# The recurrence of a fused two-layer kernel as one straight program of eighteen periods

## The chip, the cores and the metric

The kernel runs on one core of one Trainium2 chip. The metric is the device time of one execution in microseconds (us). A core has five engines with a queue of their own: PE (TensorE, matrix products), DVE (VectorE), ACT (ScalarE), POOL (GpSimd) and SP (SyncE, which here only issues transfers). They meet through semaphores: an instruction adds to one when it ends, and another engine's queue stops at a wait until the number is reached.

## The reference, cut to what matters

Layer 0 is a linear attention and a ternary feed-forward. Layer 1 adds two things to its input: an RWKV-7 recurrence over time and a transformer block with softmax attention and a mixture of 8 experts. The part of the kernel that is changed computes the two loops below at the same time, and nothing of the rest.

```python
def step(S, inp):                       # 1024 steps for each of 8 sequences, 4 heads of 64 x 64
    rt, dt, kt, vt, at, bt = inp
    sa = einsum('bhij,bhj->bhi', S, at)
    S = S * dt[:, :, None, :] + sa[..., None] * bt[:, :, None, :] + vt[..., None] * kt[:, :, None, :]
    return S, einsum('bhij,bhj->bhi', S, rt)
# then a norm per head, a bonus term, a gate g and  y * g @ w_output.T
...
# experts: e in 0..7, 2048 rows of 256 each
hmid = gelu(einsum('ecd,edf->ecf', exp_in, W1) + b1[:, None, :], approximate=False)
exp_out = einsum('ecf,efd->ecd', hmid, W2) + b2[:, None, :]
```

## The kernel before, in words

The program is a row of stages (layer 0, inputs of layer 1, softmax attention, routing, inputs of the recurrence, the recurrence, the combination). A stage's work stands in a `pr.body()`: a block in which each engine has its own instruction list. A block ends with a meeting of all five engines (line 68 in the profile's numbering); then POOL clears all 72 semaphores of the program (line 73) and the engines meet again (line 70).

The recurrence (function `recurrence`) turns 8192 rows into 16 groups of 512 rows (`GT`), two groups to a sequence. Each group is split into chunks of 32 time steps, and passes through three parts in three successive periods: the **front** (the decays and the products inside a chunk, at five levels; `diagonal`, `level`, `picked`, `scaled`), the **middle** (the inverse of the chunk's triangle by repeated squaring, then the chunk's map of the state; `inverse`, `solve`, `seen`, `own`, `maps`) and the **back** (the state carried through the 16 chunks one after the other, then read, normed, gated, projected and added to `x1`; `state`, `read_state`, `turned_y`, `outputs`). So period k works on the front of group k, the middle of group k - 1 and the back of group k - 2 at once: 18 periods for 16 groups. A period is a hand-written order of 22 ticks, and in each tick an engine takes its piece of each part.

Between these pieces lies the work of the experts, one expert to two periods, in 136 steps (`expert_places`): `turn` (transpose 256 rows, line 1495), `up` (two matmuls into one bank, line 1503, and a GELU on ACT, line 1590) and `down` (line 1510). Its places begin with tick 1 of the first period of a pair and stop a few ticks ahead of the end of the second.

`two_periods(n_, front, middle, back, ahead, e, more)` writes two periods, 0 and 1, as one body. Buffers in two copies (`ats`, `tms`, `rps`, `ys`, `vms`, `dls`) are chosen by the period's number in the pair. It is called for the first pair, then inside a loop on the engines (`nc.Fori`, line 1883) for six pairs, then for the eighth pair, and for a last pair that only finishes groups 14 and 15. So all semaphores start from zero in each pair, and all DMA addresses in the loop hang on the loop's register.

What SP does at the edges matters here. Its list for a pair begins with the load of the first 256 expert rows (`ex`, line 1185) and of the values `vm` for the next group (line 1111); each period with a back part begins with the loads of `tok` and `x1` (lines 1191, 1192) and ends with

```python
sp.wait_ge(s("out_ready"), 2 * (z + 1))
sp.dma_start(rows(io["s_sum"], n_ + k - 2, GT), x1[:, :, :]).then_inc(s("stored"), 16)
sp.wait_ge(s("stored"), 16 * (z + 1))
```

so that SP stays there until the store of `x1` (line 1217) has landed. At the end of the pair it also waits for the channels of the next group (line 1096), its values and the next expert's weights (lines 1101 to 1107).

At the start of a period DVE sets the state (line 1756, a memset, in the first period of a pair; line 1759, a copy, in the second) and then makes the transposes of `prepared` (lines 1736, 1737). The first PE instruction of a period is the state product of chunk 0 (line 1448). ACT first takes the exponential of the decays (line 1601). The last DVE instruction of a period is the addition into `x1` (line 1844), the last of PE the maps of the fourth quarter of the group (line 1430).

Of the kernel before, what the change touches and what calls it, by code (L numbers as in the profile page):

```python
# [24 lines left out]
P = 128  # L25
B, S, D = 8, 1024, 256
N = B * S
DC = D // P
G = 4
# [1014 lines left out]
def recurrence(pr, io, c):  # L1044
# [6 lines left out]
    with ExitStack() as ctx:  # L1051
# [119 lines left out]
        def two_periods(n_, front, middle, back, ahead, e, more):  # L1171

            fronts = [None if not front[k] else sum(front[:k]) for k in range(2)]
            middles = [None if not middle[k] else sum(middle[:k]) for k in range(2)]
            backs = [None if not back[k] else sum(back[:k]) for k in range(2)]

            def earlier(runs, k):

                return k == 1 and runs[0] is not None

            with pr.body() as (block, s):
                @block.sync
                def _(sp):
                    if e is not None:
                        sp.dma_start(ex[:, :, :], rows(io["s_ei"], e * EG, ET)).then_inc(s("ex_here"), 16)
                    if middle[1]:
                        load_values(sp, s, 0, n_, "v_here0")
                    for k in range(2):
                        x, z = fronts[k], backs[k]
                        if z is not None:  # L1190
                            sp.dma_start(tok[:, :, :].rearrange("p g n -> p (g n)"), io["s_tok"][bass.ds((n_ + k - 2) * P, P), :]).then_inc(s("tok_here"), 16)
                            sp.dma_start(x1[:, :, :], rows(io["s_base"], n_ + k - 2, GT)).then_inc(s("x1_here"), 16)
                        for tick in range(TICKS):
                            if x is not None and tick == RT_TICK + 1 and (k == 0 or ahead):
                                sp.wait_ge(s("tm_made"), 3 * (x + 1))
                                sp.wait_ge(s("rt_ready"), x + 1)
                                load_channels(sp, s, n_ + k + 1)
                            for place in range(PLACES):
                                what, g, f = places.get((k, tick, place), (None, 0, 0)) if e is not None else (None, 0, 0)
                                if what == "turn" and g + 1 < EG:  # L1200
                                    sp.wait_ge(s("ex_turned"), g + 1)
                                    sp.dma_start(ex[:, :, :], rows(io["s_ei"], e * EG + g + 1, ET)).then_inc(s("ex_here"), 16)
                                if what == "up" and more and (g, f) == (EG - 1, FC - 1):
                                    sp.wait_ge(s("eht_ready"), EG * FC)
                                    load_first_weights(sp, s, e + 1)
                                if what == "down" and f == FC - 1:
                                    sp.wait_ge(s("ey_ready"), g + 1)
                                    sp.dma_start(rows(io["s_eo"], e * EG + g, ET), ey[:, :, :]).then_inc(s("ey_stored"), 16)
                                    if more and g == EG - 1:
                                        load_second_weights(sp, s, e + 1)  # L1210
                        if k == 0 and front[1]:
                            if middles[0] is not None:
                                sp.wait_ge(s("mc_made"), G)
                            load_values(sp, s, 1, n_ + 1, "v_here1")
                        if z is not None:
                            sp.wait_ge(s("out_ready"), 2 * (z + 1))
                            sp.dma_start(rows(io["s_sum"], n_ + k - 2, GT), x1[:, :, :]).then_inc(s("stored"), 16)
                            sp.wait_ge(s("stored"), 16 * (z + 1))
                    if middle[1]:
                        sp.wait_ge(s("v_here0"), 16)  # L1220
                    if front[1]:
                        sp.wait_ge(s("v_here1"), 16)
                    if ahead:
                        sp.wait_ge(s("ch_here"), 160)
                    if more:
                        sp.wait_ge(s("expert_here"), 64)
                    if e is not None:
                        sp.wait_ge(s("ey_stored"), 16 * EG)

                @block.tensor  # L1230
                def _(pe):
                    def diagonal(k, x, r):

                        if k == 1 and r == 0 and earlier(fronts, k):
                            pe.wait_ge(s("ch_here"), 80)
# [64 lines left out]
                    def inverse(k, y, step, pair):  # L1300

                        at, vm = ats[1 - k], vms[1 - k]
                        if step == 0:
# [3 lines left out]
                            if k == 1:  # L1307
                                pe.wait_ge(s("v_here0"), 16)
# [19 lines left out]
                        if step == 0:  # L1328
                            if pair:
                                pe.wait_ge(s("xq_ready"), 2 * y + 1)  # L1330
                            elif earlier(backs, k):
                                pe.wait_ge(s("out_ready"), 2 * (backs[0] + 1))
# [19 lines left out]
                    def solve(k, y, pair):  # L1352
# [4 lines left out]
                        else:  # L1357
                            pe.wait_ge(s("powers_read"), 8 * (y + 1))
                            if earlier(fronts, k):
                                pe.wait_ge(s("aq_ready"), 4 * (fronts[0] + 1))  # L1360
# [8 lines left out]
                    def seen(k, y):  # L1369

                        at = ats[1 - k]
# [13 lines left out]
                    def own(k, y, pair):  # L1385

                        at, vm = ats[1 - k], vms[1 - k]
# [14 lines left out]
                    def maps(k, y, u):  # L1402

                        tm, vm = tms[1 - k], vms[1 - k]
# [31 lines left out]
                    def state(k, z, t):  # L1436

                        u, q = t // QN, t % QN
                        if t == 0:
                            if z:  # L1440
                                pe.wait_ge(s("out_ready"), 2 * z)
                            if earlier(middles, k):
                                pe.wait_ge(s("mt_ready"), G * (middles[0] + 1))
# [8 lines left out]
                    def read_state(k, z):  # L1452

                        rp = rps[k]
                        pe.wait_ge(s("st_ready"), (NCH + 1) * (z + 1))
                        if earlier(middles, k):
                            pe.wait_ge(s("rp_ready"), 2 * (middles[0] + 1))
# [10 lines left out]
                    def turned_y(k, z):  # L1468

                        pe.wait_ge(s("gated"), z + 1)  # L1470
                        for i in range(DC):
                            for u in range(G):
                                mm = pe.transpose(ps[6 + i][:, u * P:(u + 1) * P], ys[k][:, u, i * P:(i + 1) * P], c["ident"][:, :])
# [1380 lines left out]
```

## Time and profile before

| | us |
|---|---|
| median of 3 runs | 6335.75 |
| lowest, highest | 6330.96, 6345.93 |
| profiled execution, its own time | 6333.28 |
| span of that execution | 6331.6 |

| engine | busy us | share of the span |
|---|---|---|
| PE, matmuls | 5023.4 | 79% |
| PE, weight loads | 3346.1 | 53% |
| DVE | 3141.8 | 50% |
| ACT | 2033.7 | 32% |
| POOL | 1005.9 | 16% |

Times are counted from the start of the span. The recurrence runs from about 3574 to 6077 us. An engine named with q (SPq) is its queue, which issues transfers. "PEclk" is the clock granted to TensorE: 1.0 is 2.4 GHz, 0.5 is 1.2 GHz. A number in brackets at the end of a timeline row is the time for which the engine stood idle before it, and what it waited for; "issue" is a wait for nothing that the profile shows.

### The profile page before, as it was taken

The numbers are of one execution on the slowest core, as the hardware profiler recorded it, in microseconds if no ns is written. First come the engines' busy times: TensorE is split into PE (matmuls) and PEld (weight loads), VectorE is DVE, ScalarE is ACT, GpSimd is POOL, SyncE is SP. The second block draws the span as 40 slices with busy tenths as digits, with TensorE's granted clock in tenths as the row PEclk, the third lists the DMA queues.
The fourth block names the chain that finished last, engine by engine and source line by source line (L and its number), as shares of the span: only waits on it lengthen the run. The fifth ranks groups of instructions, "written<-read, shape, count | busy, mean of one in ns | idle before, by whom it ended". The sixth has DMA issues, their size and how long they took to land. (4 is left out here: it accounts for less than half of the span.)

```text
span 6331.6 us, 168965 instructions
## 1 busy us (share of the span) xinstructions
PE 5023.4 (79%) x75718; PEld 3346.1 (53%) x75718; DVE 3141.8 (50%) x5955; ACT 2033.7 (32%) x3811; POOL 1005.9 (16%) x890
## 2 busy tenths in 40 slices
PE   7799966488888888639998789898989798989710
PEld 5566644233343333634444667676767676767610
DVE  5545568666666664456665334343434343434222
ACT  2211223245555556105665222222222222222100
POOL 1022323100000000215454000000000000000153
PEclk8899988689999999768998989898989898989755
DMA  2222234544444442732443211111111111111058
GB/s 89 87 70 71 66 117 140 157 102 62 62 63 62 63 62 39 193 108 105 155 166 145 77 61 53 61 53 61 53 61 53 60 53 61 53 60 53 20 108 122
DMA packets 473719, 523.16 MB, mean 83 GB/s; under 512 B 112736, under 2 KB 420896, under 8 KB 466848
## 3 DMA queue, kind: packets, MB, share of 16 engines
q1 hardware_dynamic: 435744, 453.51, 27.2%
q0 software_dynamic: 12288, 33.57, 3.2%
q10 hardware_dynamic: 24960, 25.17, 1.2%
q8 instruction: 605, 9.91, 0.7%
q14 instruction: 122, 1.00, 0.1%
HBM read 284.48 MB, written 226.89 MB: 81 GB/s over the span
## 5 line engine op out<-in xcount | busy, mean ns | idle before, releaser
L2409 DVE TENSOR_REDUCE m_part<-m_banks 128x2 f32<-128x1024 f32 (+3 forms) x768 | 702.8, 952 | 436.1 <-PE m_banks L2310 363.3
L2386 ACT ACTIVATE m_pt<-m_banks 128x512 f32<-128x512 f32 (+3 forms) x1536 | 650.2, 493 | 533.5 <-PE m_banks L2333 279.5
L1590 ACT ACTIVATE q_eht<-q_bank,q_b 128x256 f32<-128x256 f32 x512 | 243.3, 475 | 1157.0 <-PE q_bank L1503 1157.0
L1503 PE MATMUL q_bank<-q_ext,q_w 128*128 128x256 f32 x2048 | 588.7, 412 | 14.9 <-ACT q_eht L1590 12.0
L1510 PE MATMUL q_bank<-q_w,q_eht 128*128 128x256 f32 x2048 | 572.6, 404 | 13.4 <-DVE q_ey L1820 13.1
L2306 PE MATMUL m_banks<-m_kt,m_qt 96*128 96x512 bf16 (+3 forms) x1536 | 402.7, 347 | 206.9 <-DMA m_kt<-s_kt 182.5
L2330 PE MATMUL m_banks<-m_qt,m_kt 99*128 99x512 bf16 (+3 forms) x1536 | 449.1, 351 | 8.2 <-ACT m_pt L2386 4.2
L1503 PEld LDWEIGHTS q_bank<-q_ext,q_w 128*128 128x128 f32 x2048 | 374.1, 198 | 90.9 <-ACT q_eht L1590 21.0
L1510 PEld LDWEIGHTS q_bank<-q_w,q_eht 128*128 128x128 f32 x2048 | 370.0, 194 | 79.8 <-issue 15.6
L2306 PEld LDWEIGHTS m_banks<-m_kt,m_qt 96*128 96x128 bf16 x1536 | 115.7, 102 | 487.3 <-DMA m_kt<-s_kt 209.2
L2346 PE MATMUL m_banks<-m_pt,m_v 128*32 128x512 f32 (+3 forms) x3072 | 351.1, 528 | 0.0
L1769 DVE TENSOR_TENSOR q_st<-q_bank,q_cc 128x128 f32<-128x128 f32 x256 | 74.2, 290 | 514.3 <-PE q_bank L1448 513.3
L1670 POOL TENSOR_TENSOR q_rstd<-q_var,minus_half 128x16 f32<-128x16 f32 x16 | 47.5, 2970 | 1656.0 <-DVE q_var L1795 1656.0
L1702 DVE COPY_PREDICATED q_at<-q_mask,q_bank 128x256 f32<-128x256 uint32 x512 | 246.7, 592 | 99.6 <-PE q_bank L1267 99.6
L2525 POOL TENSOR_TENSOR p_rstd<-p_var,minus_half 128x4 f32<-128x4 f32 x16 | 16.3, 1017 | 1483.5 <-DVE p_var L2620 1483.5
L414 PE MATMUL f_bank<-f_xt,f_w 128*128 128x512 f32 x512 | 226.4, 600 | 0.8 <-ACT f_xt L518 0.8
L424 PE MATMUL f_bank<-f_w,f_ht 128*128 128x256 f32 x1024 | 223.7, 379 | 0.0
L1721 DVE TENSOR_TENSOR q_chn<-q_chn,q_decay 128x1024 f32<-128x1024 f32 x128 | 151.1, 1222 | 137.9 <-PE q_bank L1267 137.9
L2330 PEld LDWEIGHTS m_banks<-m_qt,m_kt 99*128 99x128 bf16 x1536 | 151.0, 101 | 111.4 <-ACT m_pt L2386 38.7
L2333 PE MATMUL m_banks<-m_later_b,m_ident 128*128 128x128 bf16 x1024 | 209.1, 222 | 0.0
L424 PEld LDWEIGHTS f_bank<-f_w,f_ht 128*128 128x128 f32 x1024 | 193.4, 190 | 26.1 <-issue 0.5
L1267 PEld LDWEIGHTS q_bank<-q_chn 64*64 64x64 f32 x10240 | 171.5, 136 | 52.2 <-issue 51.3
(388 smaller groups left out, 9463.2 us busy)
## 6 DMA issues: line engine op xcount, KB each, us to landing
s_ch<-r_chn SPq DMA_DIRECT2D x16, 2560.0 KB, 9.5
q_chn<-s_ch SPq DMA_DIRECT2D x80, 512.0 KB, 6.0
m_qt<-s_qt SPq DMA_DIRECT2D x192, 128.0 KB, 7.5
m_kt<-s_kt SPq DMA_DIRECT2D x192, 128.0 KB, 8.1
s_tok<-r_tok SPq DMA_DIRECT2D x16, 1032.0 KB, 5.0
q_tok<-s_tok SPq DMA_DIRECT2D x16, 1032.0 KB, 6.8
s_v<-h_v SPq DMA_DIRECT2D x64, 256.0 KB, 3.2
s_ei<-m_zero ACTq DMA_DIRECT2D x16, 1024.0 KB, 14.6
```

Source lines behind the costliest of these rows:

```text
L414: mm = pe.matmul(ps[f % 4][:, :], w1[:, k, f * P:(f + 1) * P], xt[:, k, :], start=k == 0, stop=k == DC - 1)
L424: mm = pe.matmul(ps[4 + u // 2][:, (u % 2) * D:(u % 2 + 1) * D], ht[:, f, u * P:(u + 1) * P], w2[:, f, :], start=f == 0, stop=f == FC - 1)
L1503: mm = pe.matmul(ps[4][:, 0:ET], w1[:, i, f * P:(f + 1) * P], ext[:, i, :], start=i == 0, stop=i == DC - 1)
L1510: mm = pe.matmul(ps[5][:, u * D:(u + 1) * D], eht[:, f % 4, u * P:(u + 1) * P], w2[:, f, :], start=f == 0 and u == 0, stop=f == FC - 1 and ...
L1590: act.activation(eht[:, f % 4, :], ps[4][:, 0:ET], ACT.Gelu, bias=b1[:, f:f + 1]).then_inc(s("eht_ready"), 1)
L1702: dve.copy_predicated(out.rearrange("p a (b h n) -> p a b h n", h=2, n=m)[:, :, :, 1, :], late.unsqueeze(1).to_broadcast([P, G * DC * 2, C ...
L2306: mm = pe.matmul(ps[:, bank + h, 0:wd], qt[0:KR, 2 * pair + h, i * P:(i + 1) * P], kt[0:KR, 2 * pair + h, 512 * k:512 * k + wd], start=Tru ...
L2330: mm = pe.matmul(ps[:, bank, 0:512 - q0], kt[:, h, j * P:(j + 1) * P], qt[:, h, 512 * span + q0:512 * (span + 1)], start=True, stop=not ma ...
L2333: mm = pe.matmul(ps[:, bank, 0:P], ident[:, :], later_b[:, :], start=False, stop=True)
L2346: mm = pe.matmul(ps[lo:lo + VW, 7, q0:512], vs[w % RING][:, j, h, :], pt[:, g % 4, h, q0:512], start=j == 0, stop=j == 4 * span + 3, tile_ ...
L2386: act.activation(pt[:, g % 4, h, q0:512], ps[:, bank, 0:512 - q0], ACT.Exp).then_inc(s("exp_ready"), 1)
L2409: dve.tensor_reduce(part[:, i, 2 * pair:2 * pair + 2, k], ps[:, bank:bank + 2, 0:wd], AX.X, ALU.max).then_inc(s("unit_read"), 1)
```

## The change

The nine bodies of the recurrence become one. `two_periods` and the loop on the engines are replaced by `all_periods`, which writes the 18 periods one after the other into one body. The buffers are now chosen by `k % 2`, the semaphores count on over all 16 groups, and what a pair took for granted at its start (everything before it done) becomes a wait: for the channels (`ch_here`), the values (`v_here0`, `v_here1`), the expert's weights (`expert_here`), and for everything that `earlier` covers, which held in the second period of a pair only and holds now in all but the first. The order of work in the ticks is the same on all engines but SP. There, the load of a group's values stood ahead of the loads of `tok` and `x1` in a first period and ahead of the store of the period before in a second one. It now stands behind `tok` and `x1` in both.

```diff
-        def two_periods(n_, front, middle, back, ahead, e, more):
-            fronts = [None if not front[k] else sum(front[:k]) for k in range(2)]
...
+        def all_periods():
+            fronts = [k if k < NG else None for k in range(NG + 2)]
+            middles = [k - 1 if 1 <= k <= NG else None for k in range(NG + 2)]
+            backs = [k - 2 if k >= 2 else None for k in range(NG + 2)]
             def earlier(runs, k):
-                return k == 1 and runs[0] is not None
+                return k >= 1 and runs[k - 1] is not None
...
                 def _(sp):
-                    if e is not None:
-                        sp.dma_start(ex[:, :, :], rows(io["s_ei"], e * EG, ET)).then_inc(s("ex_here"), 16)
-                    if middle[1]:
-                        load_values(sp, s, 0, n_, "v_here0")
-                    for k in range(2):
+                    for k in range(NG + 2):
                         x, z = fronts[k], backs[k]
+                        e = k // 2
+                        if k % 2 == 0 and e < E:
+                            if e:
+                                sp.wait_ge(s("ex_turned"), e * EG)
+                            sp.dma_start(ex[:, :, :], rows(io["s_ei"], e * EG, ET)).then_inc(s("ex_here"), 16)
                         if z is not None:
...
+                        if x is not None:
+                            if earlier(middles, k):
+                                sp.wait_ge(s("mc_made"), G * (middles[k - 1] + 1))
+                            load_values(sp, s, k % 2, x, f"v_here{k % 2}")
                         for tick in range(TICKS):
...
-                        if k == 0 and front[1]:
-                            if middles[0] is not None:
-                                sp.wait_ge(s("mc_made"), G)
-                            load_values(sp, s, 1, n_ + 1, "v_here1")
                         if z is not None:
                             sp.wait_ge(s("out_ready"), 2 * (z + 1))
...
-                    if ahead:
-                        sp.wait_ge(s("ch_here"), 160)
-                    if more:
-                        sp.wait_ge(s("expert_here"), 64)
-                    if e is not None:
-                        sp.wait_ge(s("ey_stored"), 16 * EG)
+                    sp.wait_ge(s("ey_stored"), 16 * EG * E)
...
-                        if k == 1 and r == 0 and earlier(fronts, k):
-                            pe.wait_ge(s("ch_here"), 80)
+                        if x and r == 0:
+                            pe.wait_ge(s("ch_here"), 80 * x)
...
+                                if g and g % EG == 0:
+                                    pe.wait_ge(s("expert_here"), 64 * (g // EG))
                                 pe.wait_ge(s("ext_ready"), g + 1)
...
-        two_periods(0, (True, True), (False, True), (False, False), True, 0, True)
-        with nc.Fori(1, NG // 2 - 1) as j:
-            two_periods(j * 2, (True, True), (True, True), (True, True), True, j, True)
-        two_periods(NG - 2, (True, True), (True, True), (True, True), False, NG // 2 - 1, False)
-        two_periods(NG, (False, False), (True, False), (True, True), False, None, False)
+        all_periods()
```

## Rows read from the trace of the kernel before

**Rows 1.** Periods, x1 addition to x1 addition: us, busy by engine, PEclk, DMA share, GB/s
```profile
3724.42:3880.29 155.87, 138.59 (x3788) 110.47 (x3789) 64.10 (x155) 38.27 (x74) 15.51 (x18) 0.92 0.15 49
3880.29:4031.50 151.21, 131.26 (x3765) 105.18 (x3764) 64.91 (x153) 35.69 (x69) 11.56 (x12) 0.93 0.20 64
4031.50:4191.02 159.52, 137.25 (x3788) 109.86 (x3789) 63.36 (x155) 37.67 (x73) 15.35 (x17) 0.91 0.15 52
4191.02:4349.07 158.05, 134.88 (x3765) 107.41 (x3764) 63.21 (x153) 35.69 (x69) 11.55 (x12) 0.91 0.19 62
...
5301.18:5460.02 158.84, 136.83 (x3788) 109.59 (x3789) 63.37 (x154) 37.67 (x73) 15.36 (x17) 0.91 0.16 52
5460.02:5615.71 155.69, 133.24 (x3765) 106.76 (x3764) 63.41 (x153) 35.68 (x69) 11.57 (x12) 0.92 0.19 63
5615.71:5771.68 155.97, 137.21 (x3788) 109.68 (x3789) 64.32 (x155) 37.70 (x73) 15.51 (x17) 0.93 0.16 53
5771.68:5924.86 153.18, 130.15 (x3765) 104.08 (x3764) 64.10 (x154) 35.69 (x69) 11.57 (x12) 0.94 0.10 32
```

**Rows 2.** Waits from 3574 to 6077 us: engine, line, releaser; total us, times, longest
```profile
DVE q_st L1756 <- issue: 36.1, 5, 7.4
DVE q_st L1756 <- PEq L70: 10.3, 3, 4.4
```

**Rows 3.** Timeline around one edge between two passes of the loop
```profile
4346.82 0.29 PE L1430 MATMUL q_bank<-q_vm,q_tm 32*64 32x64 f32 x8
4347.79 1.28 DVE L1844 TENSOR_TENSOR q_x<-q_bank,q_x 128x512 f32<-128x512 f32 x2
4349.10 0.40 SPq L1217 DMA_DIRECT2D s_sum<-q_x  x1
4353.78 0.38 SPq L1185 DMA_DIRECT2D q_ex<-s_ei  x1
4356.46 0.17 DVE L1756 MEMSET q_st<- 128x128 f32 x1 [7.39 <-issue]
4356.83 0.58 PE L1448 MATMUL q_bank<-q_st,q_mt 64*64 64x64 f32 x5 [9.72 <-DVE q_st L1756]
...
4367.75 1.11 PE L1495 MATMUL q_bank<-ident,q_ex 128*128 128x128 f32 x4
```

**Rows 4.** Timeline around one start of a pair's second period, where nothing meets
```profile
4190.94 0.21 DVE L1759 COPY q_st<-q_st 128x128 f32<-128x128 f32 x1
...
4202.30 0.47 PEld L1346 LDWEIGHTS q_bank<-q_vm,q_at 32*32 32x32 f32 x27 [3.66 <-issue]
```

**Rows 5.** DMA issues from 3574 to 6077 us: KB each, median us to landing
```profile
q_tok<-s_tok SPq DMA_DIRECT2D x16, 1032.0 KB, 6.8
...
q_ex<-s_ei SPq DMA_DIRECT2D x59, 256.0 KB, 2.7
q_w<-L_ffn_W SPq DMA_DIRECT2D x14, 1024.0 KB, 5.5
q_x<-s_base SPq DMA_DIRECT2D x16, 512.0 KB, 7.5
```

**Rows 6.** Timeline of SP's queue: last load before an edge
```profile
4327.50 0.45 SPq L1107 DMA_DIRECT2D q_b<-L_ffn_b  x1
```

**Rows 7.** The first 25 us of three periods, columns as in rows 1
```profile
4349.00:4374.00 25.00, 12.56 (x345) 10.56 (x346) 4.31 (x21) 5.72 (x7) 7.00 (x9) 0.52 0.39 130
4191.00:4216.00 25.00, 20.12 (x592) 15.82 (x594) 6.73 (x25) 8.08 (x13) 5.31 (x7) 0.93 0.36 116
5615.70:5640.70 25.00, 16.98 (x604) 14.14 (x608) 7.75 (x26) 7.77 (x11) 7.16 (x9) 0.80 0.39 129
```

**Rows 8.** Timeline of the edge into the loop
```profile
3726.19 0.17 DVE L1756 MEMSET q_st<- 128x128 f32 x1 [1.77 <-PEq L70]
```

**Rows 9.** DMA queues from 3574 to 6077 us: packets, MB, share of 16 engines
```profile
q8 instruction: 475, 7.78, 1.3%
```

More of the change, by code:

```diff
@@ L1169, in _, with step_at @@
                             dve.memset(pair[e][CH * q:CH * (q + 1), :], 0)
-        def two_periods(n_, front, middle, back, ahead, e, more):
-            fronts = [None if not front[k] else sum(front[:k]) for k in range(2)]
-            middles = [None if not middle[k] else sum(middle[:k]) for k in range(2)]
-            backs = [None if not back[k] else sum(back[:k]) for k in range(2)]
+        def all_periods():
+            fronts = [k if k < NG else None for k in range(NG + 2)]
+            middles = [k - 1 if 1 <= k <= NG else None for k in range(NG + 2)]
+            backs = [k - 2 if k >= 2 else None for k in range(NG + 2)]
             def earlier(runs, k):
-                return k == 1 and runs[0] is not None
+                return k >= 1 and runs[k - 1] is not None
+            def step_at(k, tick, place):
+                what, g, f = places.get((k % 2, tick, place), (None, 0, 0)) if k // 2 < E else (None, 0, 0)
+                return what, k // 2 * EG + g, f
             with pr.body() as (block, s):
@@ L1486, in expert @@
                     def expert(k, tick, place):
-                        what, g, f = places.get((k, tick, place), (None, 0, 0)) if e is not None else (None, 0, 0)
+                        what, g, f = step_at(k, tick, place)
                         if what == "turn":
@@ L1512, in expert @@
                             mm.then_inc(s("downs_made"), 1)
-                    for k in range(2):
+                    for k in range(NG + 2):
                         x, y, z = fronts[k], middles[k], backs[k]
@@ L1578, in expert @@
                     def expert(k, tick, place):
-                        what, g, f = places.get((k, tick, place), (None, 0, 0)) if e is not None else (None, 0, 0)
+                        what, g, f = step_at(k, tick, place)
                         if what == "turn":
@@ L1590, in expert @@
                             act.activation(eht[:, f % 4, :], ps[4][:, 0:ET], ACT.Gelu, bias=b1[:, f:f + 1]).then_inc(s("eht_ready"), 1)
-                    for k in range(2):
+                    for k in range(NG + 2):
                         x, y, z = fronts[k], middles[k], backs[k]
@@ L1598, in _ @@
                                 if tick == 0:
-                                    if earlier(fronts, k):
-                                        act.wait_ge(s("ch_here"), 80)
+                                    if x:
+                                        act.wait_ge(s("ch_here"), 80 * x)
                                     act.activation(chn[:, W_, :, :], chn[:, W_, :, :], ACT.Exp).then_inc(s("d_ready"), 1)
@@ L1813, in expert @@
                     def expert(k, tick, place):
-                        what, g, f = places.get((k, tick, place), (None, 0, 0)) if e is not None else (None, 0, 0)
+                        what, g, f = step_at(k, tick, place)
                         if what == "down" and f == FC - 1:
```

97 lines of the change are left out of this document (46 added, 51 removed).

## Prediction

> **What bounds the kernel now.** The change touches the recurrence alone, so I first cut that stretch out and ask what sets its length. The page's chain reaches back only into the combination behind it, so it says nothing here. The view of windows, cut from one x1 addition to the next, gives the periods [rows 1]: 151 to 160 us each, PE with matmuls under way for 85 to 89% of it, DVE 40 to 43%, ACT under 25%. PE sets the pace, and DVE steps in its chain of state products fill its gaps. The same rows hold the main comparison. The five periods that begin with a jump of the loop are 159.5, 160.1, 159.1, 159.6 and 158.8 us long, mean 159.4 (first and last of the five are shown), and the second periods of the same pairs 158.1, 157.2, 158.5, 157.6 and 155.7, mean 157.4.
>
> Next the waits at the edges [rows 2]. DVE stands before its first memset (line 1756) eight times, together 36.1 + 10.3 = 46.4 us. Five of them are put down to "issue", 36.1 / 5 = 7.2 us each; those are the five edges at which the loop jumps back. Three are put down to the second meeting, 10.3 / 3 = 3.4 us each: the edges into the loop, out of it, and into the last pair. The timeline of one edge shows the order of things [rows 3]: PE ends at 4347.11, DVE at 4349.07, the store of x1 is issued at 4349.10, the next load at 4353.78 (SP had waited for the store, and all the others for SP), and DVE's first instruction comes at 4356.46, PE's at 4356.83. From 4349.10 to 4353.78 it is the store's landing and the two meetings; SP then runs on, and DVE and PE need some 3 us more. That last part is missing where nothing jumps. The start of a second period shows what an edge is without any of this [rows 4]: the copy of the state starts at 4190.94, and the addition into x1 ends at 4191.02 [rows 1].
>
> **The change part by part.**
>
> *Meetings, cleared semaphores and the loop's jump go.* In the new program DVE has no wait between its addition into x1 and the memset, and PE needs only the memset and the additions (`out_ready`). So each of the eight waits of DVE shrinks to what the second periods show, 0 us. All of it is on the path: PE, whose state product follows the memset by 0.37 us [rows 3] in either form, stands still in all of them. Gain 46.4 us. PE's idle time at such an edge falls from 9.72 us to about 4349.07 + 0.37 - 4347.11 = 2.3 us. What would be late next: the expert rows. SP still waits for the store, issues `ex` at about the same time as now (4353.8), and it lands 2.7 us later [rows 5], at 4356.5. PE asked for them at 4367.75 [rows 3], 10.9 us after its restart; 7.4 us earlier that is 4360.4. So 3.9 us are to spare, and without that cover the cost would be the difference, edge by edge. If the clock also stays high, PE comes up to 4 us earlier still and the cover is just gone; I cost that at nothing.
>
> *The new waits of PE, ACT and DVE* (`ch_here`, `v_here`, `expert_here`, and `earlier` in all periods) have one answer: what they wait for is done. The last of the loads that the edge waited for is issued at 4327.50 [rows 6] and needs 5.5 us [rows 5], so it has landed some 16 us before the edge. The waits on engines concern work of the period before, which ends before the memset in engine order. ACT's exponential starts earlier, right behind its last copy, and nobody is behind it. SP's new waits for `ex_turned` and `mc_made` stand behind its wait for the store, and are met by then. POOL's first work of a period is needed in tick 17.
>
> *The slow clock after a jump.* Behind a jump the granted clock is 0.52 for 25 us, and 345 matmuls are done. At the edge out of the loop, where nothing jumps, it is 0.80 and 604 matmuls; at the start of a second period 0.93 and 592 [rows 7]. Before the first of these PE had stood still for 9.7 us [rows 3]; the other two have no jump ahead of them, and the last no meeting either. So one would expect several us more for each edge. But the length of the periods denies most of it. Without the wait at their start, those with a jump last 159.4 - 7.2 = 152.2 us. The two without a jump last 155.87 - 1.77 = 154.1 us [rows 1, 8] and, with the longest of the three waits of that kind, 155.97 - 4.4 = 151.6 [rows 1, 2]. Whatever the low clock costs early is waited for anyway later. So I take 0 for the first periods. The second periods differ more: 151.2 and 153.2 in the two pairs without a jump, 157.4 in the five with one, although the loop's code is the same in the pair with 151.2. No row says why. All five could come down by 157.4 - 152.2 = 5.2 us (26 us), or by nothing, if it is a matter of how stalls happen to fall. I take half, 13 us.
>
> *The values' load moves into PE's stall.* Some 8 us into a second period PE stands still for 3.66 us with "issue" as the reason [rows 4], while tok and x1 (1032 and 512 KB, 6.8 and 7.5 us to land) come in [rows 5]. I read this stall as a wait for PE's own instructions. 7.78 MB of instructions are fetched in the recurrence [rows 9], and its seven full pairs hold 7 x 2 x (3788 + 3765) = 105742 matmuls and weight loads of PE [rows 1]. That is some 74 bytes for each, so the loop's code is fetched anew in every pass, and a straight program has no more to fetch. In a second period 512 KB more now stand in SP's queue directly behind 1544 KB. If the stall grows in proportion it is 3.66 x 512 / 1544 = 1.2 us longer, and it may be 0. As the upper bound I take a stall as long again, 3.66 us. Seven second periods are concerned (3, 5 to 15), so 0 to 25.6 us. I take 0.5 us each, 3.5 us, nearer to nothing since the block that PE waits for will mostly be asked for ahead of this load. In first periods all four loads were there before.
>
> A page bears on this. The Trainium skill (Runtime: NRT & Kernel Launch, Instruction fetch mechanics) says that a sequencer fetches the next block of its instructions by itself while it works on the present one, so that crossing into it is mostly hidden. The stall of [rows 4], which has no releaser, speaks against "hidden" for streams of matmuls this small. By the page the moved load would cost nothing.
>
> *The sum*: 46.4 + 0 + 13 - 3.5 = 55.9 us. The profiled execution took 6333.28 us, 2.5 us less than the median of the runs, so 6277.4 for it and 6335.75 - 55.9 = 6279.9 for the median.
>
> **The rivals.**
>
> *The edges alone* (0.23). The second periods keep their 157.4 us, and the moved load costs nothing or is made up for. For it: the first periods gained nothing from a better clock [rows 1, 7]. Gain 46.4 us, 6289.
>
> *All pairs like the two without a jump* (0.20). The second periods come down to 152.2. For it: two of two against none of five at 153.2 or less. Against it: a fetch that starts anew 160 us earlier has no visible way to act so late. Gain 72.4, 6263.
>
> *The moved load feeds the stall* (0.12). Each longer stall also lets the clock fall. With stalls at the upper bound, and nothing from the second periods: 46.4 - 25.6 = 20.8, so 6315.
>
> *Stalls that the transfers don't touch* (0.05). The early stalls have another cause than transfers in the way, and the moved load is free. The rest is as in the forecast: 46.4 + 13 = 59.4, so 6276. This is what the page's rule above would give.
>
> *Straight code is fetched more slowly than a loop's* (0.04). If the loop's instructions came faster for having been read before, PE would stall oftener in the pairs that are straight now. With two more stalls of 3.66 us [rows 4] in each of the 14 full periods, 102.5 - 46.4 = 56 us more gives 6392. It decides for slower from 46.4 / 14 = 3.3 us a period, about one more stall. Against it: the pairs ahead of the loop and behind it are straight already, and the latter's periods, 156.0 and 153.2 us, are not slower [rows 1].
>
> *Nothing is gained* (0.04). PE is held by the arrival of its instructions in the first ticks, and the time won at an edge is waited for a few us later. For it: the period behind the edge out of the loop did 259 matmuls more in its first 25 us [rows 7], and had only 151.6 against 152.2 us to show for it at its end. Against it: it would need to eat all of the 7.2 us too, and 154.1 at most says that it eats 2. It gives 6336 less at most 12.7, which is 0.2% of the time.
>
> **How the numbers follow.** The forecast, 6280, has 0.32. A measurement of this kernel can tell about 0.2%, 12.7 us, from no change. All cases but the last two are beyond that: faster 0.32 + 0.23 + 0.20 + 0.12 + 0.05 = 0.92, the same 0.04, slower 0.04. For the range, the lower end is the sum with the whole 26 us and a free load, 6263, less some 3 us for the spread of runs. The upper end is 6312, which takes in nearly all of the case of 6315, the stalls' upper bound. What is left out is the two last cases and the edges of the others, within 2 in 10.
>
> **What would show it.** DVE's memset of line 1756 right behind line 1844, with under 0.5 us idle, at all eight edges, and no row of lines 68 and 70 inside the recurrence: the first term. The granted clock of the first 25 us of a pair at 0.8 or more, and its first period at 152 us. Second periods between 151 and 158 us, mean near 155: the 13 us. PE's stall with "issue" some 8 us into second periods at 3.7 us plus 0.5: the moved load. And no wait of line 1495 for `q_ex`. The prediction is wrong if first periods last over 154 us (then instructions or expert rows bind).

## The result, and the profile after

The changed kernel takes 6318.76 us, median of 20 runs (6304.55 to 6329.4), against 6335.77 us for the kernel before, median of 20 runs. The ratio is 0.9972, 95% interval 0.9964 to 0.9979. So it is 17 us faster, 0.28% of the time, where 56 us were forecast, and it lies above the range's upper end of 6312. The profiled execution took 6320.49 us, with a span of 6318.7.

The timeline around a former edge between two passes of the loop, after the change (it answers to [rows 3]):

```profile
4342.09 0.29 PE L1426 MATMUL q_bank<-q_vm,q_tm 32*64 32x64 f32 x8
...
4343.06 1.28 DVE L1842 TENSOR_TENSOR q_x<-q_bank,q_x 128x512 f32<-128x512 f32 x2
4344.32 0.17 DVE L1754 MEMSET q_st<- 128x128 f32 x1
4344.37 0.37 SPq L1223 DMA_DIRECT2D s_sum<-q_x  x1
...
4344.63 0.35 PE L1444 MATMUL q_bank<-q_st,q_mt 64*64 64x64 f32 x5 [2.24 <-DVE q_st L1754]
...
4349.29 0.37 SPq L1195 DMA_DIRECT2D q_ex<-s_ei  x1
4352.45 1.12 PE L1491 MATMUL q_bank<-ident,q_ex 128*128 128x128 f32 x4 [0.50 <-DMA q_ex<-s_ei]
```

The memset follows the addition into x1 with no wait, and PE stands still for 2.24 us instead of 9.72. The expert rows come 0.50 us late here: the cover that I called "just gone" is just gone. At one of the other edges PE waits for them too, for 0.25 us. The edge does what the prediction said.

The periods after the change, from x1 addition to x1 addition (columns as in [rows 1], the first one from the end of DVE's work in period 1):

```profile
3720.50:3871.94 151.44, 137.31 (x3788) 109.77 (x3789) 64.09 (x155) 38.28 (x74) 15.51 (x17) 0.93 0.12 39
3871.94:4033.70 161.76, 136.12 (x3765) 108.74 (x3764) 63.23 (x155) 36.24 (x70) 12.69 (x14) 0.91 0.18 60
4033.70:4184.20 150.50, 134.78 (x3788) 107.20 (x3789) 63.59 (x154) 37.08 (x73) 15.71 (x16) 0.97 0.16 55
4184.20:4344.34 160.14, 135.54 (x3765) 108.28 (x3764) 63.06 (x155) 36.24 (x70) 12.66 (x14) 0.90 0.18 61
4344.34:4498.57 154.23, 139.76 (x3788) 111.02 (x3789) 64.07 (x155) 37.19 (x73) 15.21 (x16) 0.92 0.16 53
4498.57:4660.99 162.42, 136.34 (x3765) 108.55 (x3764) 63.10 (x155) 36.23 (x70) 12.67 (x14) 0.91 0.18 60
...
5440.49:5603.99 163.50, 136.97 (x3765) 108.89 (x3764) 63.17 (x155) 36.24 (x70) 12.67 (x14) 0.90 0.18 60
5603.99:5758.72 154.73, 136.68 (x3788) 109.02 (x3789) 64.08 (x155) 37.08 (x73) 15.82 (x17) 0.96 0.16 53
5758.72:5917.05 158.33, 135.52 (x3765) 107.85 (x3764) 63.22 (x154) 35.69 (x69) 12.66 (x14) 0.90 0.09 31
```

Here the gain goes. The seven first periods sum to 1073.6 us against 1109.0 before, 35.4 less, though 42.2 us of DVE's waits at their start went. The seven second periods sum to 1123.0 against 1091.4 [rows 1, first and last shown there], 31.6 more, 4.5 us each. The last pair is 5.0 us shorter and the rest of the kernel 4.1, nearly all of it ahead of the first of these windows (3724.42 against 3720.50): 35.4 - 31.6 + 5.0 + 4.1 = 12.9 us, the difference of the spans. The work per period is the same. The granted clock is 0.90 or 0.91 in second periods, where it was 0.91 to 0.94, and 0.92 to 0.97 in first ones, where it was 0.91 to 0.93. In second periods the mean fell by 0.015, from 0.919 to 0.904; as an estimate from these rows that is 0.015 x 160 = 2.4 us of the 4.5, if PE's work sets the pace.

The start of one second period after the change, and then the DMA queues from 4186.0 to 4192.9 us and in the 4.1 us behind that, in which PE restarts (packets, MB, share of 16 engines):

```profile
4184.12 0.22 DVE L1757 COPY q_st<-q_st 128x128 f32<-128x128 f32 x1
4184.23 0.36 SPq L1223 DMA_DIRECT2D s_sum<-q_x  x1
4187.14 0.33 SPq L1197 DMA_DIRECT2D q_tok<-s_tok  x1
...
4195.63 1.48 PEld L1342 LDWEIGHTS q_bank<-q_vm,q_at 32*32 32x32 f32 x56 [4.23 <-issue]
...
4201.73 0.29 DVE L1767 TENSOR_TENSOR q_st<-q_bank,q_cc 128x128 f32<-128x128 f32 x1 [11.05 <-PE q_bank L1444]
```

```profile
q1 hardware_dynamic: 960, 1.86, 78.2%
...
q1 hardware_dynamic: 481, 0.47, 34.5%
q8 instruction: 2, 0.03, 3.2%
```

And the answers to the loads and to the last row in the kernel before:

```profile
4190.44 0.58 SPq L1111 DMA_DIRECT2D q_vm<-s_tok  x1
4191.11 0.59 SPq L1217 DMA_DIRECT2D s_sum<-q_x  x1
4196.72 0.37 SPq L1191 DMA_DIRECT2D q_tok<-s_tok  x1
...
4206.85 0.29 DVE L1769 TENSOR_TENSOR q_st<-q_bank,q_cc 128x128 f32<-128x128 f32 x1 [9.34 <-PE q_bank L1448]
```

PE stands still for 4.23 us instead of 3.66 [rows 4], and no instruction packet of its queue moves from 4186.0 to 4192.9, while the data queue holds the DMA engines for 78% of the time. The first comes at 4193.1, and PE goes on 2.5 us later. The 6.9 us alone prove little, since PE's packets are 7.8 us apart at this place with the three loads moved away, too. What counts is when the packet comes: 8.9 us after the period's start, and 5.8 us after it in `loads_late` below, which has the same code for PE. Over the seven second periods it comes at 7.4 to 10.2 us with the loads and at 4.7 to 7.3 us without them, 2.4 to 3.7 us later in each. The chain's second step is 17.5 us behind the period's start (4184.20), 15.8 before (4191.02); over the seven its mean is 17.1 us against 14.3. Something less visible has changed too. The load of tok, which began 5.7 us after the x1 addition (4191.02 to 4196.72), now begins after 2.9 us (4184.20 to 4187.14). Before, the values' load lay in the queue ahead of the store; the store waited behind it, SP waited for the store, and tok for SP. With the values moved away the store lands at once, and the 1.5 MB of tok and x1 start almost 3 us earlier.

### The profile page after: what moved, and what is told of

Its sections match the earlier page's. It is cut to its first block and busy times, and to the rows that moved or that the text cites. A ratio compares the mean times of both kernels' runs of the same rounds, so it can differ in the third digit from the quotient of the medians.

```text
span 6318.7 us, 168493 instructions
## 1 busy us (share of the span) xinstructions
PE 5030.8 (80%) x75718; PEld 3348.8 (53%) x75718; DVE 3140.5 (50%) x5955; ACT 2033.2 (32%) x3811; POOL 1013.0 (16%) x890
```

## The experiments

Times are medians; "before" is the kernel before on the same chip, and a ratio is to it. Only `no_jump` and the shifted versions change or move PE's code against the kernel that they start from. Second periods are seven in each profile, and their means are over the seven.

**The values' loads put back** (`values_back`).

```diff
-                        if x is not None:                      # after tok and x1
+                        if x is not None and k % 2 == 0:       # before tok and x1
                             load_values(sp, s, k % 2, x, f"v_here{k % 2}")
...
+                        if k % 2 == 0 and k + 1 < NG:          # at the end of a first period, before the store
+                            if middles[k] is not None:
+                                sp.wait_ge(s("mc_made"), G * (middles[k] + 1))
+                            load_values(sp, s, 1, k + 1, "v_here1")
```

> The changed kernel, with the loads of the values put back where the kernel before had them: for odd groups ahead of the store of x1, for even groups ahead of tok and x1. Theory A (transfers at the edge of a period hold up PE's own instructions, and the moved 512 KB make it worse): PE's early stall in second periods falls from 4.1-5.1 us to about 3.7 us or less, the second periods from a mean of 160.4 us to 157 or below, and the time by 20 to 30 us, to about 6290-6300. Theory B (the straight code only lies differently, and stalls and low clock fall by chance; the transfers don't matter): within 5 us of the changed kernel, 6314-6324. Theory C (the clock: PE without its pauses at the edges is granted less in second periods, whatever SP does): no change either, and second periods stay at 160 with some 30 us of low clock.

6303.81 us, ratio to before 0.9950 (0.9937 to 0.9964): 15 us less than the changed kernel. Second periods have a mean of 158.6 us, where theory A wanted 157 or below, and the gain is short of its 20 to 30 us: the early stall is below 3 us in four of the seven second periods and still 3.7 to 5.0 in three. B and C, which wanted no change, fall. The early stall doesn't set a period's length by itself: the second period that begins at 4180.70 has lost its stall and still lasts 161.6 us.

**The same part alone, in the kernel before** (`values_moved_alone`): the loads of `v_here0` and `v_here1` stand behind tok and x1 in `two_periods`, all else as before.

> The kernel before, loop and meetings kept, with the values' loads behind tok and x1 as the change has them: this part of the change alone. Theory A: second periods go from 157.4 to 159-160 us, the time 8 to 20 us above before, 6344 to 6356, as putting them back in the changed kernel took 15 us off. If the move only costs where PE no longer pauses at the pair's edge (theory E: it needs the straight program beside it), within 5 us of before.

6351.23 us against 6335.01, ratio 1.0029 (1.0018 to 1.0040). It costs 16 us with the loop and meetings in place. The rows of one second period that began at 4190.86:

```profile
4190.89 0.40 SPq L1217 DMA_DIRECT2D s_sum<-q_x  x1
4194.89 0.37 SPq L1189 DMA_DIRECT2D q_tok<-s_tok  x1
...
4203.50 0.62 PEld L1346 LDWEIGHTS q_bank<-q_vm,q_at 32*32 32x32 f32 x24 [5.02 <-issue]
```

tok starts 4.0 us into the period instead of 5.7, and the stall is 5.02 us. The second periods of the five pairs with a jump go from 157.4 to a mean of 159.3 us. The two experiments agree: the moved load is worth 15 to 16 us, in either kernel. (Against the changed kernel's repeat, `after_again`, `values_back` is only 9 us faster; by the ratios, 0.9950 against 0.9972 and 0.9974, it is 14 to 15.)

**One transfer more, behind the values** (`extra_transfer`).

```diff
                             load_values(sp, s, k % 2, x, f"v_here{k % 2}")
+                        if z is not None and k % 2:
+                            sp.dma_start(rows(io["s_a"], z, GT), rows(io["s_base"], z, GT)).then_inc(s("extra"), 16)
```

> The changed kernel with one more transfer of 512 KB, behind the values' load at the start of each second period (rows of one scratch in HBM copied to another that nobody reads any more). It adds a transfer and nothing else. Theory A (transfers at the edge hold up PE's instructions): the early stall of second periods grows from 4.1-5.1 us by another 1 to 2 us, the second periods from 160.4 to 162-164, and the time by 10 to 25 us, to 6329-6344. Theory B (how the code lies) and theory D (the stall is only as long as the loads that are already there, since PE's block gets its turn ahead of a later one): within 5 us of the changed kernel.

6311.15 us, no slower than the changed kernel (6318.76 and, repeated, 6313.02). In the second period that began at 4179.09 the stall is as long as without it:

```profile
4182.88 0.54 SPq L1111 DMA_DIRECT2D q_vm<-s_tok  x1
4183.45 0.77 SPq L1204 DMA_DIRECT2D s_a<-s_base  x1
4190.26 0.82 PEld L1345 LDWEIGHTS q_bank<-q_vm,q_at 32*32 32x32 f32 x56 [3.97 <-issue]
```

So 512 KB more behind the others cost nothing, as theory D said, and theory A in the form put down for this run falls. The trace says how far that goes. PE's instruction packet came at 4187.8, when 1.66 MB had moved since the load of tok was issued; the three loads are 2.1 MB, so the data of the additional transfer moved behind the packet. The run shows that a transfer queued that far back is free, not that amounts never matter. In the changed kernel 1.71 MB had moved when the packet came, 1.58 MB of which is tok and x1: of the values themselves little stood ahead of it. What is left of the moved load is its other half: it no longer stands ahead of the store and delays tok and x1.

**tok, x1 and values at tick 12** (`loads_late`): the three loads move from the period's start into the loop over ticks, `if tick == 12:`.

> The changed kernel, with tok, x1 and the values loaded at tick 12 instead of at the start of each period. Theory A: no transfer of size runs while PE works through its small matmuls, so the stall some 7 us into second periods falls to under 2.5 us in nearly all, the second periods come down to 151-154 us and the first ones stay at 151-155: 45 to 60 us less than the changed kernel, about 6260-6275. Theory B and C: under 5 us of difference. A load that comes too late for POOL or DVE would show as a wait on tok or x1 in ticks 16 to 21.

6273.03 us, ratio 0.9902 (0.9887 to 0.9917), 46 us less than the changed kernel. Second periods have a mean of 155.0 us, 1 us more than theory A wanted, and the early stall is under 2.5 us in all seven. POOL now waits for tok, as it has nothing else to do; DVE and PE don't.

**The same in the kernel before** (`before_loads_late`; its values' loads stay).

> The kernel before, loop and meetings and all, with tok and x1 loaded at tick 12 of each period. Theory A: its second periods lose their stall of 3.7 us too and come down from 157.4 to 152-154 us, 25 to 35 us less than before, about 6300-6310; the first periods change little, since there only the values and the expert rows are left at the edge. Theory B and C: within 5 us of before.

6306.7 us, ratio 0.9953 (0.9939 to 0.9966), 30 us less. The second periods of the five pairs with a jump come down from 157.4 to 154.8 us, less far than expected, and the first ones fall by 1 us too. The loads at a period's start cost the kernel before 30 us too. With them away from there, the straight program is worth 6306.7 - 6273.0 = 34 us.

**The loads at tick 4** (`loads_tick4`).

> The changed kernel with tok, x1 and values loaded at tick 4 of each period, some 40 us into it, where PE still works through small matmuls and waits for instruction blocks too. Theory A in its narrow form (what counts is whether a load is already running when PE's sequencer asks for a block): a load of 5 to 6 us catches one or two blocks here as well, so part of the loss comes back: 6280 to 6300, between loads at tick 12 (6273) and at the start (6319), and a stall of over 3 us near 40 us in some periods. If only the start of a period is delicate, 6273 within 5.

6312.36 us, ratio 0.9971 (0.9960 to 0.9983), worse than the 6280 to 6300 expected, and as bad as the loads at the start. In the second period that began at 4175.79:

```profile
4210.97 0.47 SPq L1199 DMA_DIRECT2D q_tok<-s_tok  x1
4211.48 0.46 SPq L1200 DMA_DIRECT2D q_x<-s_base  x1
4211.98 0.67 SPq L1111 DMA_DIRECT2D q_vm<-s_tok  x1
4220.72 0.39 PEld L1340 LDWEIGHTS q_bank<-q_bai 32*32 32x32 f32 x19 [4.50 <-issue]
```

The same instructions in `loads_late`, in the second period that began at 4170.91:

```profile
4217.20 0.26 PEld L1340 LDWEIGHTS q_bank<-q_bai 32*32 32x32 f32 x19 [2.35 <-issue]
```

With the loads just ahead of it the stall at this place is 4.50 us instead of 2.35, and the early one of this period is 1.2 us, where it was 4.23 in the changed kernel. In five of the seven second periods the longest stall 34 to 56 us in is 3.2 to 4.5 us; in `loads_late` none there is over 2.6. So the loads don't make the stall, but they lengthen the one that they meet.

**The channels after the state is read** (`channels_after_read`, on top of `loads_late`).

```diff
                                 sp.wait_ge(s("rt_ready"), x + 1)
+                                if z is not None:
+                                    sp.wait_ge(s("ys_made"), z + 1)
                                 load_channels(sp, s, x + 1)
```

> The version with tok, x1 and values loaded at tick 12, and in addition the 2.5 MB of the next group's channels asked for only after PE has read the state (line 1459 of the changed kernel, 128 small matmuls in tick 16, with a stall of 2.9 to 4.4 us some 120 us into the second periods). Theory A, at a place where it hasn't been tried: that stall goes, and 2 to 3 us in 7 second periods, perhaps in first ones too, make 10 to 25 us: 6248 to 6263. Theory B: no change, 6273 within 5. If the channels then come too late for the next period's first products, it shows as a wait for them at its start and makes it slower.

6248.62 us, ratio 0.9865 (0.9840 to 0.9889), 24 us less than `loads_late`. Second periods have a mean of 152.5 us. First the version without the wait, then with it:

```profile
4287.48 2.56 SPq L1096 DMA_DIRECT2D q_chn<-s_ch  x5
...
4293.42 0.52 PEld L1460 LDWEIGHTS q_bank<-q_st,q_rp 64*32 64x32 f32 x43 [2.79 <-issue]
```

```profile
4297.24 0.52 PEld L1462 LDWEIGHTS q_bank<-q_st,q_rp 64*32 64x32 f32 x43 [0.32 <-issue]
...
4298.00 2.96 SPq L1096 DMA_DIRECT2D q_chn<-s_ch  x5
```

The stall of 2.79 us inside the reading of the state is 0.32 us. Only three of the seven second periods of `loads_late` have such a stall there (2.8 to 3.2 us), and none has one over 1 us with the wait. That is 9 of the 24 us; the rest is not traced to one place. This version is the fastest, 86 us below the kernel before, and 70 us below the change.

**The loop written out, meetings kept** (`no_jump`).

```diff
-        with nc.Fori(1, NG // 2 - 1) as j:
+        for j in range(1, NG // 2 - 1):
             two_periods(j * 2, (True, True), (True, True), (True, True), True, j, True)
```

> The kernel before, with its six loop passes written out one after the other: meetings and cleared semaphores stay, the jump of the loop and the addresses by register go. By my terms, DVE's wait falls from 7.2 to 3.4-4.4 us at five edges, 15 to 19 us less than before (6317-6321), and the second periods don't change. If a jump also costs later in the pair (slow clock, a fetch that starts anew), the second periods fall to 152 and it is 40 us less (6295). If straight code is fetched worse than looped code, it is no faster than before.

6323.01 us against 6337.18, ratio 0.9979 (0.9970 to 0.9988). DVE's waits at the edges:

```profile
DVE q_st L1756 <- PEq L70: 31.0, 8, 4.5
```

They fell from 46.4 to 31.0 us, by 15.4, and the time by 14, a little less than the 15 to 19 expected. The second periods of the five pairs that had a jump have a mean of 157.3 us, against 157.4. So a jump costs the 3 us or so that DVE and PE wait for it, and nothing that shows 160 us later. And straight code by itself cost next to nothing here: 15.4 - 14 is 1 us.

**A pause put back at the edges** (`pause_at_edge`, on `values_back`): `dve.wait_ge(s("stored"), 16 * z)` ahead of the memset of first periods.

> The changed kernel with the values' loads put back, and DVE made to wait at the start of each pair for the landing of the store of x1, as the meeting did: a pause of some 3 us for DVE and PE at 7 edges, but no meeting, no cleared semaphores, no jump. Between the version with meetings (31.0 us of DVE waits, 6323) and the one without (0 us, 6304) only 19 of 31 us came out. Theory F (a pause at an edge is partly given back, since PE's instruction blocks arrive during it): 7 x 3 = 21 us of pause cost 13 us or less, 6317 or below, with second periods 1 us or more shorter than without it. Theory G (a pause is a plain loss, and the missing 12 us are of the meetings' neighbourhood or of chance): 19 to 23 us, 6323 to 6327.

6324.18 us, 20.4 us more than `values_back`. The pause itself:

```profile
DVE q_st L1760 <- DMA s_sum<-q_x: 21.6, 7, 3.1
```

A pause of 21.6 us costs 20; by the ratios, 0.9987 (0.9977 to 0.9996) against 0.9950, it is 23. No giving back shows, and theory F falls. That leaves theory G, by which the 12 us missing between `no_jump` and `values_back` are of the meetings' neighbourhood or of chance.

**The changed kernel again** (`after_again`).

> The changed kernel itself once more, for a second profile and times on the same chip as the two others. 6314 to 6324; second periods with a mean of 159 to 161 us and an early stall of 4 to 5 us, the second state product of the chain 17 us after the period's start (14.3 us in the kernel before), if the readings of the first profile hold.

6313.02 us, ratio 0.9974 (0.9961 to 0.9987), second periods with a mean of 160.4 us, as in the first profile. The early stall is 3.1 to 5.0 us, a wider spread than expected. The time is 6 us from the first one, so differences of that size between two sets of runs say nothing here.

**PE's code shifted, straight program** (`shifted_code`: `loads_late` with 64 idle transposes of PE in the setup).

> The version with loads at tick 12, with 64 more transposes of PE in the recurrence's setup, where PE has nothing to do. They cost nothing there, but shift all later instructions of PE against the blocks in which they are fetched. Theory A: within 6 us of 6273, though the stalls fall at other places. Theory B (where the code lies decides how long second periods are): a difference of 10 us or more, either way.

6275.62 us, ratio 0.9908 (0.9890 to 0.9925), 3 us from `loads_late`.

**PE's code shifted, with the loop** (`loop_shift32`, `loop_shift64`, `loop_shift96`: the kernel before, with so many idle transposes).

```diff
+            @block.tensor
+            def _(pe):
+                for i in range(32):            # 64, 96
+                    pe.transpose(ps[0][:, 0:P], c["ident"][:, :], c["ident"][:, :])
```

> The kernel before, with 32 more transposes of PE in the recurrence's setup, where PE is idle. The loop's code is the same, but begins a quarter of a block later. Theory H (the loop of the kernel before lies well by chance, and its six passes repeat that; straight code goes through all placements): of the three shifted kernels at least two are slower than before by 5 us or more, the second periods of the loop at 158 to 162 us instead of 157.4, and their mean near the straight program's. Theory J (straight code as such costs the 13 to 17 us): all three within 5 us of before, 6330 to 6340.

> As loop_shift32, with 64 transposes, half a block. Theory H: another time than before and than loop_shift32, by 5 us or more to either side, the same early stall in all six passes but of another length than 3.4 to 3.8 us. Theory J: 6330 to 6340.

> As loop_shift32, with 96 transposes, three quarters of a block. Theory H: different again, by 5 us or more from at least one of the others, mean of the four placements of the loop above before's time. Theory J: 6330 to 6340.

6328.18, 6357.22 and 6373.43 us against 6327.43 for the kernel before on the same chip: ratios 0.9997 (0.9988 to 1.0006), 1.0048 (1.0034 to 1.0061) and 1.0073 (1.0059 to 1.0087). The same work, with the same waits at the edges (46.0 to 47.6 us), takes up to 46 us longer by where PE's code begins. The transposes themselves are not what costs: with 96 of them DVE's first memset behind the setup, at the edge into the loop, comes at 3721.0 us, and at 3726.2 in the kernel before [rows 8]. Periods of the loop with 96 transposes:

```profile
3876.34:4035.99 159.65, 136.06 (x3765) 107.29 (x3764) 62.98 (x153) 35.69 (x69) 11.57 (x12) 0.91 0.19 61
4035.99:4197.30 161.31, 135.87 (x3788) 108.30 (x3789) 63.40 (x155) 37.67 (x73) 15.89 (x17) 0.94 0.16 51
4197.30:4359.00 161.70, 137.13 (x3765) 108.42 (x3764) 63.14 (x154) 35.70 (x69) 11.56 (x12) 0.90 0.19 60
```

The four placements of the loop have a mean 19 us above the one of the kernel before, which shares the best place with `loop_shift32`. Two of three are far slower and one is equal, as theory H asked, and J falls by its own numbers. But H's account of where the time goes missed. The second periods have means of 154.0, 155.6 and 159.0 us, against 155.9 in the kernel before; only the last lies in the 158 to 162 that H wanted. With 32 and 64 transposes the first periods are the longer ones instead, 162.2 and 160.7 us against 158.9 (means of six). The profiled execution with 64 transposes took 6338.46 us, well below its median, so its periods show only part of the loss.

## Why the prediction missed

**What bounds the kernel, and the edges: right.** PE sets the pace, and 46.4 us of DVE's waits went at the eight edges. That they lie on the path is shown by the pause put back, 20 us for 21.6, and by the loop written out, 14 us for 15.4.

**The slow clock, first periods: right, nearly.** I took 0. The first 25 us behind a former jump run at 0.73 of the clock instead of 0.52 and hold 765 matmuls instead of 345 ([rows 7] before), though 0.73 is less than the 0.8 that I had asked for. And still the first periods gain 7 us less than the waits that went (35.4 of 42.2):

```profile
4344.30:4369.30 25.00, 21.81 (x765) 17.82 (x769) 9.54 (x30) 7.79 (x12) 6.86 (x8) 0.73 0.38 130
```

Their mean is 153.4 us, where I had 152. Four of the seven last over 154 us (154.2 to 156.3), which was my sign that instructions or expert rows bind. The expert rows cost under 1 us in all.

**The slow clock, second periods: the step that failed.** It read "All five could come down by 157.4 - 152.2 = 5.2 us", and I took half, 13 us gained. They didn't come down: the seven went to 160.4 us, and with the moved load put back (`values_back`) to 158.6, above the 155.9 of the kernel before. I had set two pairs against five and found no cause, and yet counted half the difference. The loop written out shows that the jump acts only where it is (157.3 us in place of 157.4). What told the seven periods of the kernel before apart stood in its trace. In the three short ones, 151.2, 155.7 and 153.2 us, PE's instruction packet came 7.0, 7.3 and 5.7 us after the start, and the early stall was 2.6, 2.3 and 1.1 us. In the four of 157.2 to 158.5 us it came at 7.8 to 9.0 us, and the stall was 3.3 to 3.7. That goes together, but no experiment on these seven shows that the one made the other.

**The moved load: right place, wrong mechanism, a quarter of the size.** The term was 3.5 us with 25.6 as its bound; it is 15 to 16. I asked what the load adds behind tok and x1 (little, since hardly any of its data had moved when PE's packet came) and not what it had held back while it stood ahead of the store. The diff shows it: the load was moved past the store and SP's wait behind the store, and both count. The rule of the Trainium skill that I weighed (Runtime: NRT & Kernel Launch, Instruction fetch mechanics), that crossing into the next block of instructions is mostly hidden, doesn't hold in these stretches: loads away from the small matmuls gave 46 us in the straight program, and 30 in the one before. Had I priced this, the loads' place would have been seen as worth as much as the whole change.

The Trainium skill (DMA: Bandwidth & Descriptors, Queues, rings and completion order) says that a DMA engine takes turns between the queues that have work, a packet at a time. `extra_transfer`, where PE's packet came ahead of the last transfer's data, is at least not against that. The packet comes 2.4 to 3.7 us later with the loads in flight than without them. No view shows when it was asked for, so whether such turns alone make that delay stays open.

**What the straight program loses besides.** 46.4 - 15 = 31 us should have been left, and 17 were measured. The rest, about 14 us, is there without the loads too: 34 us instead of 46.4 between the two versions with late loads. My theory was that the loop of the kernel before has one placement of its code, used six times and the best of the four tried, while straight code goes through many. The spread of 46 us would be more than enough for the 14. But `no_jump` speaks against it: its code is straight too and it lost 1 us by it, and in its seven second periods PE's first two instruction packets, counted from 4 us ahead of the start, come within 0.8 us of where they come in `values_back`. What goes missing does so between these two, when the meetings go: 31.0 us of waits less and a time 19 us less. By the intervals of their ratios, 0.9979 (0.9970 to 0.9988) and 0.9950 (0.9937 to 0.9964), that shortfall of 12 us is hardly clear of the scatter. Its cause stays open.

**The rivals.** "The moved load feeds the stall" came nearest (6315), partly for its reason: the clock of second periods did fall, and nothing came from them. That its sum is within 4 us is luck as well: its load term was 25.6 us and measured 15, and 14 us that it didn't have filled the gap. "Stalls that the transfers don't touch" falls by `loads_late`. "The edges alone" and "all like the two without a jump" were too low, and straight code is not fetched more slowly than a loop's, by `no_jump`.

**The ledger**: 46.4 forecast and there; 13 forecast and not there; 3.5 forecast, 15 measured; and 14 unforeseen and unexplained, which is what is left over: 46.4 - 15 - 14 = 17 us.

## What to carry to other kernels

Where PE works through thousands of small matmuls, its own instructions are a stream that shares the DMA engines with the data. Place large loads away from such stretches (here tick 12, some 76 us into a period, was good and tick 4, some 40 us in, was not, which took a trial of each), and look for "issue" stalls of 2 to 5 us in the row of weight loads just behind a load of a megabyte. When a transfer is moved, ask what it delayed where it stood, not only what it delays where it goes. Before a difference of 0.5% is read as the worth of a change in such a kernel, shift the code by some idle instructions and measure again.

## What the runs showed of the hardware

- The same program with 32, 64 or 96 idle PE transposes ahead of the loop differs by 0.8, 30 and 46 us of 6327, with the same waits at the meetings.
- With tok, x1 and the values in flight, PE's instruction packet came 8.9 us after the start of the period (4193.1), and PE stood still for 4.23 us. With the loads elsewhere it came after 5.8 us (the first row is the instruction queue from 4176 to 4179), and the same place in the code has a stall of 0.91 us:

```profile
q8 instruction: 1, 0.02, 2.0%
...
4179.02 0.82 PEld L1343 LDWEIGHTS q_bank<-q_vm,q_at 32*32 32x32 f32 x56 [0.91 <-issue]
```

- Nine bodies with their meetings and cleared semaphores cost 31.0 us of waits at eight edges when nothing jumps, and the five jumps another 15.4.
